# A gated cross-attention layer: the next row's x normalised and transposed earlier, x loaded twice, k laid out before q

### Which function is being tuned?

```python
# x (16, 256, 256); ctx_1024 (16, 77, 256); 8 heads of 64; all float32
lat = ln(ln_plain(x)) * lat_w + lat_b          # layernorm of a layernorm
med = ln(ctx_1024) * med_w + med_b
q = lat @ Wq
k, v = split(concat([lat @ Wkv, med @ Wkv]))   # 256 + 77 = 333 keys
attn = softmax(q k^T * 8)                      # per head
x = x + tanh(g_xattn) * ((attn @ v) @ Wo)
y = ln_plain(x)
h = gelu(y @ fq(W_fc).T + b_fc + 2 * (y @ A_fc.T) @ B_fc.T)        # 1024 wide
x = x + tanh(g_ffn) * (h @ fq(W_proj).T + b_proj + 2 * (h @ A_proj.T) @ B_proj.T)
# fq: fake quantisation of the weight to 8 bits, per tensor
```

### What does the change do?

The items of `FILL` stand in other steps: LN of the next row in step 1 (was 6), XT and XS in step 5 (was 7), its first half of k in steps 7 and 9 (was 9 and 10), its first half of q in step 10 (was 8), all four FC in step 8 (was 7). `xn` has memory of its own. `x_in` and `c_in` have one slot; x is loaded a second time into `x_res` for the residual. The first group of k is laid out before that of q. Each transposed bank is released by itself, after the affine, where both were released after the split. TensorE waits for the second group of k's layout before the next row's first k, and for the split there.

```diff
 FILL = [
-    [("PJ", -2, 0, 0)],
-    [("PJ", -2, 0, 1), ("PJ", -2, 0, 2)],
-    [("PJ", -2, 0, 3)],
-    [("V", 0, 2), ("WO", -1, 0)],
+    [("PJ", -2, 0, 0), ("PJ", -2, 0, 1)],
+    [("PJ", -2, 0, 2), ("LN", 1)],
+    [("V", 0, 2)],
+    [("PJ", -2, 0, 3), ("WO", -1, 0)],
     [("WO", -1, 1)],
-    [("PJ", -2, 1, 0), ("PJ", -2, 1, 1)],
-    [("PJ", -2, 1, 2), ("YT", -1), ("LN", 1)],
-    [("PJ", -2, 1, 3), ("FC", -1, 0), ("FC", -1, 1), ("FC", -1, 2), ("XT", 1), ("XS", 1), ("FC", -1, 3)],
+    [("XT", 1), ("XS", 1), ("PJ", -2, 1, 0)],
+    [("PJ", -2, 1, 1), ("PJ", -2, 1, 2), ("YT", -1)],
+    [("K", 1, 0), ("PJ", -2, 1, 3)],
+    [("FC", -1, 0), ("FC", -1, 1), ("FC", -1, 2), ("FC", -1, 3)],
+    [("K", 1, 1)],
     [("Q", 1, 0)],
-    [("K", 1, 0)],
-    [("K", 1, 1)],
     [("V", 1, 0)],
     [("V", 1, 1)],
     [("K", 1, 2)],
     [("K", 1, 3)],
     [("Q", 1, 1)],
 ]
...
-        x_in = sb("x_in", [P, 2, RT, D])
-        c_in = sb("c_in", [P, 2, D])
+        x_in = sb("x_in", [P, RT, D])
+        c_in = sb("c_in", [P, D])
+        x_res = sb("x_res", [P, RT, D])
+        xn = sb("xn", [P, RT, D])
...
-        y = xn = rows[:, 4, :, :]
+        y = rows[:, 4, :, :]
...
-                if steady or 0 <= b + 1 < B:
-                    if steady or b >= 1:
-                        sp.wait_ge(x_used, tok.due(x_used))
-                    load(b + 1, 1 - parity)
...
                     staged()
+                    lay_out_k(0)
+                    staged()
                     lay_out_q(0)
-                    staged()
-                    lay_out_k(0)
+                if steady or 0 <= b < B - 2:
+                    load(b + 2)
+                if steady or 0 <= b < B:
+                    if steady or b >= 1:
+                        sp.wait_ge(x_res_used, tok.due(x_res_used))
+                    load_residual(b)
...
-                    last = nc.vector.tensor_scalar(xt[:, t, N:KEYS], g_ps[k][:, N:KEYS], affine_w[:, 1, t:t + 1],
-                                                   affine_b[:, 1, t:t + 1], ALU.mult, ALU.add)
-                last.then_inc(xt_ready, 1)
+                    nc.vector.tensor_scalar(xt[:, t, N:KEYS], g_ps[k][:, N:KEYS], affine_w[:, 1, t:t + 1],
+                                            affine_b[:, 1, t:t + 1], ALU.mult, ALU.add).then_inc((g_free[k], xt_ready)[t], 1)
+                nc.vector.memset(scratch[:, RT + 4:RT + 5], 0.0).then_inc(g_free[banks[1]], 1)
...
-                nc.vector.tensor_tensor(x1[:, t, :], g_ps[k][:, 0:D], x_in[:, parity, t, :], ALU.add).then_inc(vector_self, 1)
+                nc.vector.tensor_tensor(x1[:, t, :], g_ps[k][:, 0:D], x_res[:, t, :], ALU.add).then_inc(vector_self, 1)
...
                 elif name in ("Q", "K"):
+                    if name == "K" and args[0] == 0:
+                        pe.wait_ge(xt_split, tok.due(xt_split))
+                        if not first:
+                            wait_for_k(1)
```

More of the change, by code:

```diff
@@ L262, in gated_layer_kernel @@
         h_hl = [sb(f"h_{p}", [P, FT, N], F32R) for p in ("hi", "lo")]
-        scratch = sb("scratch", [P, RT + 4])
+        scratch = sb("scratch", [P, RT + 5])
         def flat(t):
@@ L300, in gated_layer_kernel @@
         quant_rounded, quant_ready = sem("quant_rounded"), sem("quant_ready")
-        x_loaded = [sem(f"x_loaded{a}") for a in range(2)]
-        x_used = sem("x_used")
+        x_loaded = sem("x_loaded")
+        x_res_loaded, x_res_used = sem("x_res_loaded"), sem("x_res_used")
         stats_ready = sem("stats_ready")
@@ L387, in _, with row_of, load, load_residual @@
             tok = Tokens(sp)
[L388 to L393, removed]
+            def row_of(source, b):
+                return source[b] if isinstance(b, int) else source[bass.ds(b, 1)].rearrange("o n d -> (o n) d")
+            def load(b):
+                sp.dma_start(x_in[:, :, :], row_of(x, b).rearrange("(t p) d -> p t d", p=P)).then_inc(x_loaded, 16)
+                sp.dma_start(c_in[0:M, :], row_of(ctx_in, b)).then_inc(x_loaded, 16)
+            def load_residual(b):
+                sp.dma_start(x_res[:, :, :], row_of(x, b).rearrange("(t p) d -> p t d", p=P)).then_inc(x_res_loaded, 16)
             def store(b, t):
@@ L431, in iteration @@
                     store(b - 2, 0)
-                if steady or 0 <= b + 1 < B:
-                    if steady or b >= 1:
-                        sp.wait_ge(x_used, tok.due(x_used))
-                    load(b + 1, 1 - parity)
                 if not steady and b == -1:
+                    load(0)
                     with nc.allow_non_contiguous_dma(reason="weights of one element a partition"):
@@ L458, in iteration @@
                         lay_out_q(g)
+                    load(1)
                     sp.wait_ge(proj_w_lo, 4)
@@ L486, in _, with layer_norm @@
                                     base=0, pattern=[[-1, P]], channel_multiplier=1).then_inc(consts_ready, 1)
-            def layer_norm(b, parity):
+            def layer_norm():
                 pool.wait_ge(stats_ready, tok.due(stats_ready))
@@ L497, in layer_norm @@
                 for t in range(RT):
-                    nc.gpsimd.tensor_scalar(xn[:, t, :], x_in[:, parity, t, :], neg_mean[:, t:t + 1], rstd[:, t:t + 1],
+                    nc.gpsimd.tensor_scalar(xn[:, t, :], x_in[:, t, :], neg_mean[:, t:t + 1], rstd[:, t:t + 1],
                                             ALU.add, ALU.mult).then_inc(xn_ready, 1)
-                nc.gpsimd.tensor_scalar(cn[0:M, :], c_in[0:M, parity, :], neg_mean[0:M, 2:3], rstd[0:M, 2:3],
+                nc.gpsimd.tensor_scalar(cn[0:M, :], c_in[0:M, :], neg_mean[0:M, 2:3], rstd[0:M, 2:3],
                                         ALU.add, ALU.mult).then_inc(xn_ready, 1)
@@ L506, in layer_norm_2 @@
                 if t == RT - 1:
-                    last.then_inc(x_used, 1)
+                    last.then_inc(x_res_used, 1)
                 nc.gpsimd.tensor_scalar(spread2[:, t:t + 1], moments2[:, t, 1:2], 1.0, EPS, ALU.mult, ALU.add).then_inc(pool_self, 1)
@@ L529, in iteration @@
                         if name == "LN":
-                            layer_norm(b + rel, (parity + rel) % 2)
+                            layer_norm()
                         elif name == "WO":
@@ L616, in quantisation_scale, with layer_norm_stats @@
                 dve.wait_ge(*own())
-            def layer_norm_stats(parity):
-                dve.wait_ge(x_loaded[parity], tok.due(x_loaded[parity], 32))
+            def layer_norm_stats():
+                dve.wait_ge(x_loaded, tok.due(x_loaded, 32))
                 for t in range(RT):
-                    nc.vector.bn_stats(stats[:, t, :], x_in[:, parity, t, :])
-                nc.vector.bn_stats(stats[0:M, 2, :], c_in[0:M, parity, :]).then_inc(vector_self, 1)
+                    nc.vector.bn_stats(stats[:, t, :], x_in[:, t, :])
+                nc.vector.bn_stats(stats[0:M, 2, :], c_in[0:M, :]).then_inc(vector_self, 1)
                 dve.wait_ge(*own())
@@ L634, in affine_xt, with residual @@
                                             affine_b[:, 0, t:t + 1], ALU.mult, ALU.add)
-                    last = nc.vector.tensor_scalar(xt[:, t, N:KEYS], g_ps[k][:, N:KEYS], affine_w[:, 1, t:t + 1],
-                                                   affine_b[:, 1, t:t + 1], ALU.mult, ALU.add)
-                last.then_inc(xt_ready, 1)
-            def residual(k, parity, t):
+                    nc.vector.tensor_scalar(xt[:, t, N:KEYS], g_ps[k][:, N:KEYS], affine_w[:, 1, t:t + 1],
+                                            affine_b[:, 1, t:t + 1], ALU.mult, ALU.add).then_inc((g_free[k], xt_ready)[t], 1)
+                nc.vector.memset(scratch[:, RT + 4:RT + 5], 0.0).then_inc(g_free[banks[1]], 1)
+            def residual(k, t):
+                if t == 0:
+                    dve.wait_ge(x_res_loaded, tok.due(x_res_loaded, 16))
                 dve.wait_ge(g_to_vector, tok.due(g_to_vector))
-                nc.vector.tensor_tensor(x1[:, t, :], g_ps[k][:, 0:D], x_in[:, parity, t, :], ALU.add).then_inc(vector_self, 1)
+                nc.vector.tensor_tensor(x1[:, t, :], g_ps[k][:, 0:D], x_res[:, t, :], ALU.add).then_inc(vector_self, 1)
                 dve.wait_ge(*own())
@@ L680, in iteration @@
                         if name == "LN":
-                            layer_norm_stats(pr)
+                            layer_norm_stats()
                         elif name == "XT":
@@ L688, in iteration @@
                         elif name == "WO":
-                            residual(k, pr, args[0])
+                            residual(k, args[0])
                         elif name == "PJ":
@@ L796, in settle @@
                     if k in busy:
[L797 to L800, removed]
+                        busy.pop(k)
+                        pe.wait_ge(g_free[k], tok.due(g_free[k]))
             def settle_stages(*names):
                 for k in range(BANKS):
-                    if k in busy and busy[k][1] in names:
```

(20 more changed lines are left out.)

### Where does the old version spend its time?

How to read it: one execution, slowest core, us unless ns; L and a number is a source line. 1 busy time by engine, 2 the same in 40 slices (tenths; PEclk the granted TensorE clock), 3 DMA queues, 4 the chain that set the end, 5 groups by cost and what they waited for, 6 DMA issues and landing times.

```text
span 902.2 us, 15780 instructions
## 1 busy us (share of the span) xinstructions
PE 768.7 (85%) x5378; PEld 711.7 (79%) x5378; DVE 707.6 (78%) x1905; ACT 551.4 (61%) x1373; POOL 229.2 (25%) x362
## 2 busy tenths in 40 slices
PE   3577888989888998989898998989898998989776
PEld 3346778979878888978888887978888888979676
DVE  4597887878878888888888887888788888878652
ACT  3233757666755767666675757676675767666632
POOL 2054050222305041231405041231405041231212
PEclk9757989999999999999999999999999999999889
DMA  7601223333231333323141333333141333333000
GB/s 215 163 1 47 69 56 78 99 83 98 50 96 43 82 98 77 98 71 95 43 116 42 90 90 77 98 77 88 42 117 42 83 98 77 100 76 92 7 7 18
DMA packets 71860, 69.88 MB, mean 77 GB/s; under 512 B 10661, under 2 KB 70790, under 8 KB 71830
## 3 DMA queue, kind: packets, MB, share of 16 engines
q1 hardware_dynamic: 71830, 69.49, 30.7%
HBM read 9.82 MB, written 4.19 MB: 16 GB/s over the span
## 4 chain that ended last, share of the span: by engine, by line
DVE 33%; PE 29%; ACT 15%; SPq 9%; issue 7%; DMA 6%; POOL 2%; DVEq 0%; POOLq 0%
PE g_ps L816 6%; ACT probs L754 6%; DVE neg_max L664 6%; PE g_ps L818 5%; SPq L421 5%; PE g_ps L817 5%; DMA k_full<-k_stage 5%; DVE probs L676 4%; ACT h L761 3%; PE pt_ps L848 3%; SPq L412 3%; PE o_ps L862 3%; DVE pt_lo L597 3%; DVE h_hi L696 3%; PE s_ps L840 3%
## 5 line engine op out<-in xcount | busy, mean ns | idle before, releaser
L754 ACT ACTIVATE probs<-s_ps,neg_max 128x333 f32<-128x333 f32 x256 | 138.3, 540 | 133.7 <-DVE neg_max L664 129.6
L777 ACT ACTIVATE pt_hi<-pt_ps 128x384 fp32r<-128x384 f32 x256 | 125.0, 488 | 54.5 <-PE pt_ps L848 54.2
L848 PE MATMUL pt_ps<-ident,probs 128*128 128x128 f32 (+1 forms) x768 | 134.5, 287 | 15.9 <-DVE probs L676 15.8
L664 DVE TENSOR_REDUCE neg_max<-s_ps 128x1 f32<-128x333 f32 x256 | 126.4, 494 | 21.3 <-PE s_ps L840 19.7
L597 DVE TENSOR_TENSOR pt_lo<-pt_ps,pt_hi 128x384 fp32r<-128x384 f32 x256 | 140.2, 547 | 0.7 <-ACT pt_hi L777 0.6
L840 PE MATMUL s_ps<-k_full,q_full 128*128 128x334 f32 x512 | 136.4, 349 | 3.4 <-issue 3.4
L505 POOL TENSOR_SCALAR neg_mean<-moments 128x1 f32<-128x1 f32 x32 | 6.1, 191 | 481.3 <-DVE moments L647 479.2
L848 PEld LDWEIGHTS pt_ps<-ident,probs 128*128 128x128 f32 (+1 forms) x768 | 100.2, 150 | 31.2 <-issue 10.9
L862 PE MATMUL o_ps<-pt_hi,v 128*128 128x256 f32 (+1 forms) x384 | 114.3, 325 | 0.0
L676 DVE TENSOR_SCALAR probs<-probs,inv_sums 128x333 f32<-128x333 f32 x256 | 103.6, 405 | 9.0
L862 PE MATMUL o_ps<-pt_lo,v 128*128 128x256 f32 (+1 forms) x384 | 102.2, 292 | 0.0
(11 more groups left out here) (129 smaller groups left out, 2038.9 us busy)
## 6 DMA issues: line engine op xcount, KB each, us to landing
q_full<-q_stage SPq DMA_DIRECT2D x256, 128.0 KB, 2.5
k_full<-k_stage SPq DMA_DIRECT2D x128, 167.0 KB, 3.1
x_in<-in_x SPq DMA_DIRECT2D x16, 256.0 KB
out<-rows SPq DMA_DIRECT2D x32, 128.0 KB, 1.7
c_in<-in_ctx SPq DMA_DIRECT2D x16, 77.0 KB
rows<-in_L_xattn_Wkv SPq DMA_DIRECT2D x2, 512.0 KB, 5.6
wfc_in<-in_L_ffn_W_fc SPq DMA_DIRECT2D x1, 1024.0 KB, 8.7
wpj_in<-in_L_ffn_W_proj SPq DMA_DIRECT2D x1, 1024.0 KB, 9.6
```

Source lines behind the costliest of these rows:

```text
L664: nc.vector.tensor_reduce(neg_max[:, s % 4:s % 4 + 1], s_ps[s % 2][:, 0:KEYS], AX.X, ALU.max, negate=True).then_inc(max_ready, 1)
L754: nc.scalar.activation(probs[s % 2][:, :], s_ps[s % 2][:, 0:KEYS], ACT.Exp, bias=neg_max[:, s % 4:s % 4 + 1], accum_out=sums[:, s:s + 1]). ...
L777: nc.scalar.activation(hi, source, ACT.Copy).then_inc(pt_hi_ready, 1)
L848: last = nc.tensor.transpose(pt_ps[r][0:KROWS[c], c * P:(c + 1) * P], probs[r][:, c * P:c * P + KROWS[c]], ident[:, :])
```

### How fast was the old version?

| what | value |
|---|---|
| time, median of 3 runs | 899.68 us (899.6 to 901.95) |
| the profiled execution's own time | 904.1 us |
| its span in the profile | 902.2 us |
| mean granted TensorE clock | 0.939 of full speed |
| PE busy | 768.7 us (85%) |
| DVE busy | 707.6 us (78%) |
| ACT busy | 551.4 us (61%) |
| POOL busy | 229.2 us (25%) |
| q_full transfers | 256 of 128 KB, 2.5 us to landing |
| k_full transfers | 128 of 167 KB, 3.1 us to landing |

### Faster or slower?

The kernel now needs 0.94% more time.

The changed kernel takes 911.6 us (median of 11 runs, 905.8 to 913.97) where the kernel before took 901.36 us in the runs beside it (11 runs, 899.6 to 907.72). The ratio is 1.0094, with a 95% interval of 1.0067 to 1.0122: about 0.9% slower, where 4% faster was forecast. The profiled execution has a span of 910.4 us (before: 902.2) and a mean granted clock of 0.949 (before: 0.939).

The account below looks back on a forecast made before the run. TensorE was taken to set the pace, busy 46.65 of 50.80 us a row. Waits of 4.6 us a row, less 1, 1 and about 0.3, left 2.3, or 34 us over fifteen rows: 866 us, between 845 and 889.

Parts of the forecast that it names:

- three of its waits: TensorE's waits for the x split, FFN banks and k's transfers: 36.6 us over eight rows, 4.6 us a row, to go.
- wait for the split of the transposed x: TensorE's wait for xt_lo, 14.8 us over eight rows, should go nearly whole with transposes in step 5, first reader in 7.
- wait for the banks: TensorE's wait for FFN banks that the transposes need, 10.3 us over eight rows, should go nearly whole.
- The k transfers: TensorE's wait for k's layout transfers, 11.5 us over eight rows, should go: staged in step 9, wanted only in 13.
- The clock that the prediction hoped for: A little TensorE clock may come back, as the stretch behind the idle time was granted 0.89; no time given.
- The wait of the output projection: Step 3: statistics moved to step 1 delay the last head's split that the projection waits for; cost 1 us a row.
- Step 8: Four FFN products on three banks: the fourth waits for the first's Gelu behind a function-table reload; cost 1 us a row.
- The strongest way to the other side: Early statistics and packed step 8 each stall VectorE's chain some 2.5 us; row grows 0.5 us, about 907 us; slower 0.11.
- the second load of x: Reloading x for the residual was claimed to cost transfers only, off the path.

### Why was the prediction wrong?

It forecast 866 us from 899.68, and the changed kernel took 911.6 us against 901.36 us, ratio 1.0094.

**The main cause.** The prediction started from TensorE as the engine that sets the pace, because it is busy 46.65 of 50.80 us. The rearrangement did away with three of its waits, 4.6 us a row, but only the one for k's transfers was on the path, and others of the same sum came in their place (43.2 us over eight rows, 41.3 before). In the greater part of a steady row the pace is set by the softmax chain: in every step VectorE takes the row maximum, ScalarE the exponential, VectorE the reciprocal and the scaling, and then VectorE does the items of that step, in program order. TensorE waits for that chain, although it is the busier engine. Leaving out 1.9 us of TensorE's products a row shortened rows at full clock (TensorE is granted half of it, 1.2 GHz of 2.4, for a stretch of the others) by nothing to 0.5 us, from 50.06 to 50.04 and 49.57; leaving out VectorE's statistics, 1.25 us, shortened the step that holds them by 1.24 us, and the kernel took 879.1 us instead of 911.6. An instruction that moves from one step to another stays on such a chain at its full length. TensorE's products are on the path in three places: the output projection in step 3 (2.2 us at full clock), the fourth FFN product in step 8 once the casts there are short (1.7 us), and step 0 of every second row, behind the end of the loop body.

**The step that failed** is the sum: it took 14.8 us (wait for the split of the transposed x) and 10.3 us (wait for the banks) over eight rows as time to be had. The chain of the kernel before runs through that stretch almost without TensorE (the gap ahead of 491.50 is a slow cast of 1.39 us on VectorE):

```profile
488.52 1.35 DVE h_hi L696
...
491.50 0.53 DVE xt L633
492.03 0.27 DVE xt L635
492.30 0.45 DVE xt L633
492.75 0.28 DVE xt L635
...
493.05 0.76 ACT xt_hi L766
```

And the chain of the kernel after, where the transposes stand in step 5, has the same pieces at the same lengths:

```profile
439.85 0.53 DVE xt L644
440.37 0.27 DVE xt L646
440.64 0.45 DVE xt L644
441.09 0.27 DVE xt L646
...
441.39 0.77 ACT xt_hi L779
...
442.18 0.85 DVE xt_lo L699
```

Step 5 grew by 2.8 us (2.04 to 4.88 on the mean). Against the kernel before with only k's order changed, steps 5 to 8 of a row without half clock take 0.67 us less, though the statistics have left them; steps 0 to 2, where they went, take 1.7 us more (7.3 against 5.6 on the mean of two successive rows; 1.2 of it in step 1, and in step 0 of every second row 0.65, where the chain runs through TensorE and two items stand instead of one); the other steps take the same. That is 1.1 us more in all, 15 us over 14 rows.

**The k transfers** were right in mechanism: 11.5 us over eight rows is 1.44 a row, 20 us over 14 rows, and with k first alone the kernel before took 880.3 us instead of 898.7. The total is near in part by luck: at full clock a row fell by 1.05 us (49.88 to 48.83), and part of the rest goes with fewer rows that have a stretch at half clock, 6 instead of 11 of rows 2 to 14. The changed kernel contains this gain and gives it back: its rows 1 to 14 take 716.3 us, against 690.6 with k first alone. Of these 25.6 us, 15 are those 1.1 us a row. Some 9 more are the clock: 9 rows with a half-clock stretch at 1.6 us each, against 6 rows at about 1 us (0.42 us in step 8 and 0.53 us in steps 9 and 10). The clock that the prediction hoped for did not come back: over 300 to 700 us it was granted 0.97 where the kernel before had 0.98, and the stretch moved from step 8 to step 3.

**The wait of the output projection** for the last head's split was foreseen, at 1 us a row. It measured 2.15 us, and it had a price of its own that was not foreseen: TensorE ran the products behind it at a granted 0.51 in most rows, 0.21 us each instead of 0.12. With the statistics gone the wait was 0.9 us, the clock stayed at 1.00, and the half of the gain that goes with the clock was 15 us. All four kernels with a wait of 2.15 to 2.5 us have the stretch there in 7 to 10 of 13 rows, and the four with 0.9 us or less in none. That the longer wait is what brings the clock down is an inference from this; no run held the wait and changed only the clock, and why 3 to 6 rows with the same wait keep it stays open.

**Step 8** was put at 1 us a row for the fourth product's bank. That wait is 5.3 us over eight rows, 0.7 a row. On the chain stand three casts of `h`, not two, that take 1.28 to 1.32 us instead of 0.20. They are not worth what they seem: with GpSimd's colliding subtraction cut away the kernel gained only 9.2 us, since the path over the fourth product on TensorE, its Gelu and the function table's reload is nearly as long.

**Row 0** was not looked at, and it is most of what was measured as a loss: 81.0 us against 73.6. The layernorm in step 1 puts ordinary GpSimd work directly ahead of its maximum over the partitions, which then starts 5.82 us after GpSimd's last instruction, and VectorE waits 2.1 us there for x and ctx, which are loaded later than before. With the layernorm of that one row put back behind the maximum, row 0 took 73.0 us and the kernel 903.9 us, still 0.4% above the kernel before.

The strongest way to the other side that the prediction named, statistics and a packed step 8 that stall VectorE's chain, at 907 us, had the right engine. It was given a small chance because the waits of TensorE were read as the cause and not as the shadow of that chain. The part of the statistics is shown; of the packed step 8 only what stands above. That its 907 us lies so near the 911.6 is in part luck: rows 1 to 14 grew by only 2.5 us in all, and the larger part of the loss is row 0, which it did not have.

That the second load of x costs nothing was not tested by itself. After, no wait of TensorE in 300 to 700 us ends with a transfer.

### What carries over to other kernels?

Before a wait of the busiest engine is booked as gain, follow the chain through that stretch: if it runs over the engine waited for, and that engine does the same work elsewhere in the row, moving the wait gains nothing. A cheap test tells the two apart: leave out some of one engine's work, then some of the other's, and see which one the row follows, comparing rows at the same clock (here half of what one such cut gained was TensorE's clock). And look at the first round by itself when a table of steps is shared by a prologue: work that is harmless in the steady rows may stand ahead of something slow there.

### What did the runs show of the hardware?

GpSimd's maximum over the partitions came 5.82 us after its last ordinary instruction, with nothing to wait for; behind 25.83 us of idle time the gap did not show. The next ordinary instruction came 7.37 us after the maximum, and 6.96 and 7.28 us in two kernels where the maximum stood behind idle time. For the first part of that gap GpSimd had VectorE's rounded weights to wait for, 1.9 us of the 7.37 and 4.2 of the 7.28; the gap is as long in both. The Trainium skill, page GPSIMD Engine Reference, section Instruction dispatch, puts a load of about 6 us, invisible in the profile, on the first call of a freshly loaded kernel. By that page the first gap is such a load; the trace agrees with the size of the first gap (5.82 us) and shows another, of about 7 us, on the way back.

A cast of 128x256 elements took 0.20 us of VectorE's chain, and 1.28 to 1.35 us when it met GpSimd's subtraction of 1.28 us; with that subtraction on 8 of 256 columns no cast on the chain shown above was slow. The Trainium skill, page SBUF — State Buffer, section Who interferes with whom, says that such a cast and a GpSimd instruction take turns for a whole instruction at a time. The trace agrees: the slow cast is about as long as the subtraction it meets and ends some 0.15 us behind it, and the subtraction takes its 1.28 us with such a cast or without.
